# Graph network layers on one core: a bf16 ring for the edge counts, the middle parts on one engine, tables and gathers asked for earlier

## What was changed

The counts get a ring of their own, in bf16 (count_ring); the fp32 strip keeps the weights alone. VectorE adds to the ring only the first of the 20 columns of each PSUM table of counts; the other 19 are copied there by ScalarE (copy_counts), over what the ring held. ScalarE reads their place into a register (column). PE waits for this copy (copied) before it uses the PSUM slot again, and VectorE for the copy before its own column add. GpSimd clears only the weights' blocks and small ends of the count ring. The middle parts of all eight tiles are multiplied by VectorE, in two halves, where ScalarE made four of the eight. Four count tables instead of one are read back before the layer stage, the last weight block is stored in one transfer, and the sums of weights are cut in eight pieces in place of five, at another place. The gathers of the first two groups of four tiles are issued at the end of graph_layers and are waited for in the attention stage. The examination of the edges also tests that no step between groups is over the reach.

```diff
+                q = {NT - 7: 0, NT - 4: 1}.get(b, -1)
+                if q >= 0:
+                    sp.wait_ge(counts_stored, 16 * (q + 1))
+                    sp.dma_start(first_tables[q][:].rearrange("p t c -> p (t c)"), c_blocks[q]).then_inc(first_landed[q], 16)
...
+            for q in range(2, FIRST_TABLES):
+                sp.dma_start(first_tables[q][:].rearrange("p t c -> p (t c)"), c_blocks[q]).then_inc(first_landed[q], 16)
...
             for b in range(NT - 2):
-                if b % SLOTS_B == 0:
+                first = b % SLOTS_B == 0
+                if first:
                     pool.wait_ge(folded, b // SLOTS_B + 1)
-                    nc.gpsimd.memset(strip[:, :, :, RING:RING + REACH], 0.0).then_inc(overlap_clear, 1)
-                pool.wait_ge(converted, b + 1)
-                clear(b, 0, head, heads_clear)
+                    pool.wait_ge(count_folded, b // SLOTS_B + 1)
+                    nc.gpsimd.memset(count_ring[:, :, RING:RING + REACH], 0.0)
+                    nc.gpsimd.memset(strip[:, :, RING:RING + REACH], 0.0).then_inc(overlap_clear, 1)
+                    pool.wait_ge(converted, b + 1)
+                    nc.gpsimd.memset(count_ring[:, :, 0:REACH], 0.0)
                 pool.wait_ge(weights_stored[b % SLOTS_B], 16 * (b // SLOTS_B + 1))
-                clear(b, 1, head, heads_clear)
-                clear(b, 0, tail, tails_clear)
-                clear(b, 1, tail, tails_clear)
-            pool.wait_ge(block_done, NT)
+                nc.gpsimd.memset(strip[:, :, slot(b)][:, :, 0:REACH], 0.0).then_inc(heads_clear, 1)
+                nc.gpsimd.memset(strip[:, :, slot(b)][:, :, REACH:LANES], 0.0).then_inc(tails_clear, 1)
...
+            def column(q, n):
+
+                why = "a node number less RING times the multiples of RING up to it"
+                _, at = nc.values_load_multi_w_load_instructions(ring_col[0:1, bass.ds(q, n)], engines=(mybir.EngineType.Activation,),
+                                                                 min_val=0, max_val=RING - 1, skip_runtime_bounds_check_because=why)
+                return at
+
+            def copy_counts(q, at):
+
+                act.wait_ge(columns_added, q + 1)
+                cells = ps_four[at[1]][:, 0, 0:NT * REACH].rearrange("p (t n) -> p t n", n=REACH)[:, :, 1:REACH]
+                nc.scalar.activation(count_ring[:, :, 1:RING + REACH][:, :, bass.ds(at[0], REACH - 1)], cells, ACT.Copy).then_inc(copied, 1)
...
+                done = nc.scalar.copy(counts[:, some, 0:LANES], count_ring[:, some, bass.ds((r + 2) % SLOTS_B * LANES, LANES)])
...
                 for k in batches:
                     g, s = 4 * r - 2 + k, k % 2
+                    behind = reaches(g, 1)
+                    if behind:
+                        at = column(2 * g - 2, 2)
+                    if k == 1 and reaches(r, 3):
+                        act.wait_ge(heads_clear, r - 2)
                     act.wait_ge(lo_ready, g + 1)
                     for j in range(G):
-                        for part in range(2 if j < BY_ACT else 1):
-                            done = nc.scalar.activation(hot_lo[s][:, 1 + part, j, :], hot_lo[s][:, 0, j, :], ACT.Copy,
-                                                        scale=parts[:, part, bass.ds(g * G + j, 1)])
+                        done = nc.scalar.activation(hot_lo[s][:, 1, j, :], hot_lo[s][:, 0, j, :], ACT.Copy,
+                                                    scale=parts[:, 0, bass.ds(g * G + j, 1)])
                         if j % 2 == 1:
                             done.then_inc(parts_ready, 1)
-                            u = 4 * k + j // 2
-                            if u in CONVERT_AT and reaches(r, 2):
-                                convert(r, CONVERT_AT.index(u))
+                        if j == 4 and behind:
+                            if isinstance(g, int) and g == 1:
+                                act.wait_ge(ring_clear, 1)
+                            copy_counts(2 * g - 2, (at[0], 0))
+                        u = 4 * k + j // 2
+                        if j % 2 == 1 and k > 0 and u in CONVERT_AT and reaches(r, 2):
+                            convert(r, CONVERT_AT.index(u))
+                    if behind:
+                        copy_counts(2 * g - 1, (at[1], 1))
...
                             pe.wait_ge(added, q - 1)
+                            pe.wait_ge(copied, q - 1)
...
-            def middle(g, s):
-                n, m = P // 2, G - BY_ACT
-                table = middle2[:, bass.ds(g * G + BY_ACT, m), :].unsqueeze(2).broadcast_to((P, m, n, 2))
-                nc.vector.tensor_tensor(pairs(hot_lo[s][:, 2, BY_ACT:G, :], n), pairs(hot_lo[s][:, 0, BY_ACT:G, :], n), table, ALU.mult)
+            def middle(g, s, half):
+                n, m = P // 2, G // 2
+                tiles_of = slice(half * m, (half + 1) * m)
+                table = middle2[:, bass.ds(g * G + half * m, m), :].unsqueeze(2).broadcast_to((P, m, n, 2))
...
             def add(q, u, at):
-                cells = strip[:, :, :, bass.ds(at, REACH)]
+                cells = strip[:, :, bass.ds(at, REACH)]
+                new = ps_four[u][:, :, 0:NT * REACH].rearrange("p c (t n) -> p c t n", n=REACH)
                 if reaches(q, 1):
                     dve.wait_ge(added, q)
                 dve.wait_ge(multiplied, q + 1)
-                nc.vector.tensor_tensor(cells, cells, ps_four[u][:, :, 0:NT * REACH].rearrange("p c (t n) -> p c t n", n=REACH),
-                                        ALU.add).then_inc(added, 1)
+                if reaches(q, 1):
+                    dve.wait_ge(copied, q)
+                first = count_ring[:, :, bass.ds(at, 1)]
+                nc.vector.tensor_tensor(first, first, new[:, 0, :, 0:1], ALU.add).then_inc(columns_added, 1)
+                nc.vector.tensor_tensor(cells, cells, new[:, 1], ALU.add).then_inc(added, 1)
...
             def fold(r):
 
-                nc.vector.tensor_tensor(strip[:, :, :, 0:REACH], strip[:, :, :, 0:REACH], strip[:, :, :, RING:RING + REACH],
+                nc.vector.tensor_tensor(strip[:, :, 0:REACH], strip[:, :, 0:REACH], strip[:, :, RING:RING + REACH],
                                         ALU.add).then_inc(folded, 1)
+                dve.wait_ge(copied, min(8 * r - 4, NQ))
+                nc.vector.tensor_tensor(count_ring[:, :, 0:REACH], count_ring[:, :, 0:REACH], count_ring[:, :, RING:RING + REACH],
+                                        ALU.add).then_inc(count_folded, 1)
...
+                    dve.wait_ge(converted, r - 2)
+                    dve.wait_ge(heads_clear, r - 2)
                     dve.wait_ge(overlap_clear, (r - 3) // SLOTS_B + 1)
                 if reaches(r, 4):
-                    dve.wait_ge(tails_clear, 2 * (r - 3))
+                    dve.wait_ge(tails_clear, r - 3)
...
                         third(g + 1, s)
+                        middle(g + 1, s, 0)
                         places(g + 1, s, 0)
                     if closes and not folds:
                         dve.wait_ge(block_done, r - 1)
                     add(2 * g, 0, at[0])
                     if more:
-                        middle(g + 1, s)
+                        middle(g + 1, s, 1)
...
-            load(1)
             sp.dma_start(wsb[0][0:D], weights[0]).then_inc(first_loaded, 16)
             sp.dma_start(wsb[0][D:D + 1], rows[0].unsqueeze(0)).then_inc(first_loaded, 16)
-            load(2)
-            load(3)
             for k in range(1, PASSES):
                 sp.dma_start(wsb[k][0:D], weights[k]).then_inc(loaded, 16)
             for k in range(1, 4):
                 sp.dma_start(bias_row[k][:], rows[k].partition_broadcast(P)).then_inc(loaded, 16)
+            sp.dma_start(w_blocks[NT - 1].rearrange("p (t c) -> p t c", c=L), strip[:, :, 0:L]).then_inc(last_stored, 16)
+            load(4)
+            load(5)
             for k in range(8):
                 sp.dma_start(cols[:, k:k + 1], columns[k].unsqueeze(1)).then_inc(loaded, 16)
             sp.dma_start(wkvq[0:D, :], kvq_w).then_inc(loaded, 16)
             sp.dma_start(wkvq[D:D + 1, :], kvq_b).then_inc(loaded, 16)
-            last_weights = strip[:, 1, :, 0:L]
-            for j in range(4, 4 + 5):
-                load(j)
-                some = chunk(j - 4)
-                sp.dma_start(w_blocks[NT - 1].rearrange("p (t c) -> p t c", c=L)[:, some, :], last_weights[:, some, :]).then_inc(last_stored, 16)
-            load(9)
-            sp.wait_ge(last_stored, 16 * 6)
+            load(6)
+            sp.wait_ge(last_stored, 16 * 2)
             sp.dma_start(wrow[:], w_blocks[:, L + 1, :].rearrange("b (t c) -> b t c", c=L)).then_inc(wrow_loaded, 16)
-            for j in range(10, JOBS):
+            for j in range(7, JOBS):
...
+            pool.wait_ge(early_src_ready, AHEAD)
+            pool.wait_ge(kv_stored, 16 * (1 + CHUNKS))
+            for q in range(AHEAD):
+                for k in range(Q4):
```

(99 more changed lines are left out.)

82 lines of the change are left out of this document (42 added, 40 removed).

## The computation

```python
def segsum(rows): return jax.ops.segment_sum(rows, dst, N)
# layer 0: out and in degrees
agg = segsum(x[src] * clip(out_deg, 1)[src] ** -0.5) * clip(in_deg, 1) ** -0.5
x = layernorm(x + where(in_deg > 0, agg, x) @ W + b)
# layer 1: three convolutions with edge weights ew, normalised by the weighted degree (+ self loops)
h = segsum((h @ W)[src] * dis[src] * ew * dis[dst]) + b        # three times, relu between
# layer 2: two convolutions without weights, graph norm, relu, residual
h = relu(graph_norm(segsum((h @ W)[src]) + b)) + h             # twice
# layer 3: 8 heads of 12
score = exp(clip(sum(K[src] * Q[dst] / sqrt(12) * (edge_attr @ We + be), -1), -5, 5))
x = layernorm(x + segsum(V[src] * score) / (segsum(score) + 1e-6))
```

## Where the time went without the edit

| | before |
|---|---|
| median of 3 runs | 2686.97 us (2681.71 to 2699.89) |
| the profiled execution: time, span | 2687.03 us, 2685.1 us |
| PE, VectorE (DVE), ScalarE (ACT), GpSimd (POOL) busy | 2002.4, 1362.4, 999.8, 955.9 us |
| L797 DVE add of both tables to the ring, 128x1000 | x202, mean 1188 ns |
| L678 ACT product of one-hot and part, 128x128 | x1212, 371.4 us together |
| L668 ACT conversion of counts, 128x625 (window 150 to 950 us) | x103, mean 713 ns |
| L783 DVE middle parts, 128x512 (the same window) | x81, mean 416 ns |

### One profiled run, no edit

How to read it: one execution, slowest core, us unless ns; L and a number is a source line. 1 busy time by engine, 2 the same in 40 slices (tenths; PEclk the granted TensorE clock), 3 DMA queues, 4 the chain that set the end, 5 groups by cost and what they waited for, 6 DMA issues and landing times. The chain is left out here.

```text
span 2685.1 us, 46886 instructions
## 1 busy us (share of the span) xinstructions
PE 2002.4 (75%) x14784; PEld 1741.1 (65%) x14785; DVE 1362.4 (51%) x3360; ACT 999.8 (37%) x2697; POOL 955.9 (36%) x947
## 2 busy tenths in 40 slices
PE   7888898879999999999716556566565655655656
PEld 3666666657999999878515556555565555655655
DVE  5999999976111134332414444444444444444545
ACT  4888888863100011121312233233233333323323
POOL 2123222310000000000255565665665655656562
PEclk9999989989999999999755555555555555555555
DMA  1576677687878787557244444444444444444442
GB/s 49 93 123 109 113 121 123 112 198 255 308 288 289 287 287 283 213 177 240 61 127 135 126 123 133 122 131 131 124 131 124 130 130 113 135 128 124 132 123 53
DMA packets 225380, 416.46 MB, mean 155 GB/s; under 512 B 130818, under 2 KB 150296, under 8 KB 215448
## 3 DMA queue, kind: packets, MB, share of 16 engines
q1 hardware_dynamic: 186414, 334.76, 44.6%
q0 software_dynamic: 38784, 79.48, 11.4%
HBM read 347.71 MB, written 66.43 MB: 154 GB/s over the span
## 5 line engine op out<-in xcount | busy, mean ns | idle before, releaser
L2350 POOL DMA_INDIRECT attention_windowed_vkv<-kv_dram,ttention_windowed_vsrc x808 | 782.5, 968 | 509.5 <-issue 296.9
L2441 PE MATMUL attention_windowed_vps_e<-attention_windowed_vwe,attention_windowed_vattr 97*128 97x96 f32 x1616 | 418.0, 426 | 207.9 <-issue 201.5
L2455 PE MATMUL attention_windowed_vps_s<-attention_windowed_hot,attention_windowed_vmsg 128*104 128x32 f32 x1616 | 330.0, 347 | 296.6 <-issue 266.4
L2455 PEld LDWEIGHTS attention_windowed_vps_s<-attention_windowed_hot,attention_windowed_vmsg 128*104 128x104 f32 x1616 | 312.7, 285 | 324.0 <-issue 282.4
L2441 PEld LDWEIGHTS attention_windowed_vps_e<-attention_windowed_vwe,attention_windowed_vattr 97*128 97x128 f32 x1616 | 374.4, 328 | 214.9 <-issue 214.8
L1269 PE MATMUL graph_layers_acc<-graph_layers_w_tab,graph_layers_g 125*96 125x125 f32 x3750 | 417.7, 269 | 0.0
L1269 PEld LDWEIGHTS graph_layers_acc<-graph_layers_w_tab,graph_layers_g 125*96 125x96 f32 x3750 | 406.6, 163 | 0.0
L678 ACT ACTIVATE add_edges_hot_lo<-add_edges_hot_lo,parts 128x128 bf16<-128x128 bf16 x1212 | 371.4, 387 | 94.5 <-DVE add_edges_hot_lo L761 94.5
L729 PE MATMUL add_edges_ps_four<-add_edges_hot,add_edges_hot_lo 128*128 128x200 bf16 x2424 | 335.5, 260 | 0.0
L2383 ACT ACTIVATE attention_windowed_vmsg<-ttention_windowed_vscore 128x32 f32<-128x32 f32 x202 | 46.3, 229 | 773.2 <-DVE ttention_windowed_vscore L2516 511.5
L2510 DVE TENSOR_TENSOR attention_windowed_vprod<-attention_windowed_vkv,attention_windowed_vps_q 128x384 f32<-128x384 f32 x202 | 110.8, 549 | 417.6 <-remote 399.7
(11 more groups left out here) (244 smaller groups left out, 2567.9 us busy)
## 6 DMA issues: line engine op xcount, KB each, us to landing
graph_layers_w_tab<-w_blocks SPq DMA_DIRECT2D x75, 1562.5 KB
graph_layers_c_tab<-c_blocks SPq DMA_DIRECT2D x56, 800.0 KB
attention_windowed_vattr<-in_attr_T SPq DMA_DIRECT2D x202, 192.0 KB
attention_windowed_vdrow<-dstf_dram SPq DMA_DIRECT2D x202, 192.0 KB
w_blocks<-strip SPq DMA_DIRECT2D x24, 1562.5 KB, 13.8
c_blocks<-add_edges_counts SPq DMA_DIRECT2D x24, 800.0 KB, 5.0
first_table<-c_blocks SPq DMA_DIRECT2D x19, 800.0 KB, 4.5
attention_windowed_vkv<-kv_dram,ttention_windowed_vsrc POOLq DMA_INDIRECT x808
```

The lines of the kernel that those rows point to most:

```text
L2350: nc.gpsimd.indirect_dma_start(out=kv[s][:, k, :], out_offset=None, in_=kv_dram, in_offset=bass.IndirectOffsetOnAxis(ap=src4[s][:, k:k + 1 ...
L2441: nc.tensor.matmul(ps_e[s % BANKS][:, k, :], attr[:, s, k * P:(k + 1) * P], wes[:], start=True, stop=True)
L2455: last = nc.tensor.matmul(ps_s[s % 2], msg[s][:, k, :], hot[s][:, k, :], start=k == 0, stop=k == Q4 - 1)
```

## Forecast, written ahead of the run

The prediction took VectorE, busy 99.87 of 100 us, to bound the edge stage, with PE next. Savings of 40 us there, 3 in the layer stage and 4 from early gathers gave 2687 - 47 = 2640 us, range 2615 to 2664.

## On the chip

The kernel now needs 0.74% more time.

| | before | after |
|---|---|---|
| median | 2686.73 us (22 runs, 2676.52 to 2699.89) | 2709.71 us (22 runs, 2692.0 to 2740.87) |
| ratio after / before | | 1.0074, 95% interval 1.0055 to 1.0094 |
| edge stage ends (store of the last count block) | 575.5 us | 604.7 us |
| from there to the start of attention | 780.0 us | 789.5 us |
| attention | 1329.6 us | 1358.0 us |

The kernel became 0.74% slower; 2640 us was predicted, in a range of 2615 to 2664. The profiled execution of the changed kernel took 2753.79 us, well above its median, and its attention stage is longer than that of any other trace here (1314 to 1347 us); so mainly its edge stage is read, which ends at 604.7 us and has the same six stops as that of experiment 2, where this stage is unchanged and ends at 609.4 us.

A forecast was written before the change was run, and what follows sets the result against it.

The forecast's parts named there:

- VectorE's work was to fall by 0.50 us a batch: Edge stage: smaller adds save VectorE 0.84 us a batch, middle parts cost 0.34; VectorE alone would allow 4.50.
- A batch was to take 4.60 us: Edge stage: a batch falls from 5.00 to 4.60 us, with PE as second bound; 40 us less over 101.
- The chain of column add, copy and next use of the slot: Edge stage: this new wait chain leaves under a microsecond of slack where three conversions fall in one batch.
- The way to the other side: Edge stage: PE waits for ScalarE's copies in each batch, which then takes about 5.2 us; the kernel takes 2700 us.
- Three us were to come from the layer stage: Layer stage: it begins with more tables present and spreads its degree sums, some 3 us less.
- Four us were to come from the early gathers: Before attention: eight gathers (10 us) move ahead of the barrier and partly hold it back; 4 us less.

The follow-up runs named there:

- experiment 2: The changed kernel with all gathers issued in the attention stage again, the edge stage staying as changed: 2723.37 us (4 runs), ratio 1.0141 to the kernel before.

## Looking back

### Why the prediction was wrong

**The outcome and its main cause.** 2640 us was predicted and 2709.71 measured, against 2686.73 before. The main cause is one wait in the edge stage. The change makes PE wait, before it uses a PSUM slot again, for ScalarE's copy of the counts in it; ScalarE works in program order, and ahead of that copy stands the conversion of a finished block. Once in four rounds (a round is four batches) the block is finished only after VectorE has folded the end of the ring onto its head, and then ScalarE stands 3.1 to 3.2 us, PE 3.5 to 3.9 us, and PE's granted clock is at half, 1.2 of 2.4 GHz, for 14 to 21 us. Six such rounds took 168.0 us. With nothing altered but the places of the conversions in ScalarE's order, three pairs of products later, they took 120.7 us and the kernel 2662.19 us, 0.74% faster than before (0.9926, 0.9901 to 0.9952). So the 47.5 us between the two kernels are this wait and what hangs on it. PE stood still for 22.0 us of it. Most of the remaining 25 goes with the half clock, in 15 us of which 71 matmuls were issued where the kernel with the later conversions issues about 130; that share is an estimate, as the stop and the clock were never taken apart.

**VectorE's work was to fall by 0.50 us a batch: the right sign, about four fifths of the size.** The parts had their forecast durations: the column add occupies 0.11 us (162.89 to 163.00 in the changed kernel's trace), the add of 500 elements 0.58 (to 163.58), half a batch of middle parts 0.33. VectorE was busy 374.45 of 400 us in the kernel with the later conversions, 4.68 us a batch, where 4.50 was forecast and the kernel before had 5.1. The sum started from a steady batch of 5.00 us and so left out closing a block and folding the ring, 0.1 us a batch together. VectorE's busy share fell from 99% to 94% of the same 400 us.

**A batch was to take 4.60 us: this step failed.** It stood for 40 of the 47 us forecast. Outside the fold rounds and the first, four batches took 20.3 us in the changed kernel and 20.1 with the later conversions, 5.0 to 5.1 a batch; before they took 20.3. PE's own work was as forecast (355.50 of 400 us, 4.45 us a batch), and so was ScalarE's (334.23, 4.2 a batch). What the forecast left out is that the three engines, 84 to 94% busy, wait for each other: with the later conversions VectorE waited 19.0 us in 400 for ScalarE's copy and PE 29.4. Relieving one link hardly helped: with four PSUM banks for the counts PE waited only 11.1 us for the copy, a round took 19.9 us and the kernel 2666.99 us, no faster, as VectorE's own wait stayed at 18.6. With three of five conversions left out, 0.45 us a batch less on ScalarE, a batch fell to about 4.9 us. How the remaining distance to 4.68 us divides between the engines isn't settled. A part may be a stop of ScalarE of 1.4 to 1.5 us in 16 of the 24 rounds with the later conversions, which the kernel before didn't have. The profile shows no release for it, and its cause, the register loads that the change puts into ScalarE's program among others, was not tried.

**The chain of column add, copy and next use of the slot was to keep slack of under a microsecond, where three conversions fall in one batch: the right place was looked at in the wrong round.** The forecast followed the copy through a steady round. It never followed it through the round with the fold, where the conversion's own wait is longest, and so put this wait at nothing; it cost 47.5 us. In the kernel before, ScalarE stood 2.3 us at the same conversion, and no wait of PE in the stage is put down to ScalarE. One of the six such rows of its trace:

```profile
169.41 0.73 ACT L668 ACTIVATE add_edges_counts<-strip 128x625 bf16 x1 [2.30 <-DVE strip L803]
```

**The way to the other side was 2700 us, if PE waits for ScalarE's copies in each batch: near the measured time, by another course.** PE does wait for the copies, but most batches keep their pace; six rounds of 25 carry the loss. That the two times lie close is luck.

**The clock wasn't in the sum at all.** The kernel before ran the edge stage at full clock but for one stretch of 14 us; the forecast took that for granted. In the changed kernel the clock was 0.92 from 100 to 500 us. The Trainium skill, TensorE: Matmul & The Clock Gate, Part 1: The HAM clock gate, says that the throttled clock is the default state and that activity releases it. The trace agrees: after each stop of 3.5 us and more the clock was 0.5, and it came back with PE at work, though only after 14 to 21 us; in the parts of these six stretches that lie wholly at half clock PE was busy 90.82 of 91 us.

**Three us were to come from the layer stage, by more tables present at its start: not found.** From the end of the edge stage to attention the kernel without early gathers took 781.7 us in its trace, and the kernel before 780.0. The tables that are present early win nothing there that can be seen: PE's first product waited for the split of x in both (11.00 us before, 12.50 after).

**Four us were to come from the early gathers: the sign is right, the size open.** They hold the barrier back by 7.1 us (788.8 against 781.7 from the end of the edge stage). What they win behind it is hidden by the attention stage's own spread, 1314 to 1358 us in the traces with early gathers, 1326 and 1330 in the two without. With them undone the kernel took 2723.37 us (4 runs) against 2709.71, so they cost nothing and are not the cause of the loss.

**What the change could have brought.** 2686.73 to 2662.19 us is 24.5 us, half of the 47 forecast. In the traces 20.6 of it lie in the edge stage, and not in the pace of the steady rounds: 5.9 us in the first round (24.3 to 18.4), 11.0 in the six fold rounds (131.7 to 120.7; one of those of the kernel before had a stretch at half clock), 1.5 in the round behind that one, and 2 in the 16 others together.

### What to carry to other kernels

Before an engine's work is put behind other work in another engine's program order, list the waits that already stand in that order, and look at their longest instance and not at their mean: a wait that cost nothing becomes a stop of everybody who waits for what now stands behind it. Put such work ahead of the wait, or the waiting piece later, as soon as there is slack for it. And where three engines are each near nine tenths busy and hand buffers to each other, half a microsecond taken from the fullest is no half microsecond of the period; look at the slowest kind of round, one by one, before adding up.

### What the runs showed that was not expected

- A stop of PE of 3.5 to 3.9 us was followed by half clock in all six cases of the changed kernel, and in all six of the kernel without early gathers. Shorter ones mostly weren't, and their length doesn't tell which: in the kernel before, a wait of 1.38 us that ended at 334.87 us was followed by half clock from 337 to 350 us, and one of 1.38 us that ended at 88.49 us was not. With four PSUM banks a wait of 1.41 us was followed by it, with three of five conversions left out one of 1.37 us. What decides between those was not tried.
- The first round of four batches fell from 24.3 us to 18.2 in the changed kernel and to 18.4, 20.1, 18.4 and 21.9 in its variants. GpSimd's clear of the ring ahead of it was 5.72 us for 6750 elements a partition, where it had been 11.35 us for 13500. Whether that is the reason was not tried.
- ScalarE has stops with no release that the profile shows: 21 of 0.7 to 1.1 us in the edge stage of the changed kernel, and 16 of 1.4 to 1.5 us with the later conversions. The kernel before has none of half a microsecond.
